# Cross-attention kernel: the query bias blocks copied by ScalarE, and another order of the set-up fills

### What is the reference?

```python
# layer 0, one head
q = x1 @ Wq.T + bq; k = x2 @ Wk.T + bk; v = x2 @ Wv.T + bv
attn = softmax(q @ k.T)
out = attn @ v
s = out @ W1.T + b1 + out @ W2.T + b2 + out @ W3.T + b3
x = gamma * (out * sigmoid(s)) + x1
# layer 1, 16 heads of 64
qh = heads(x @ wq + bq); kh = heads(ctx @ wk + bk); vh = heads(ctx @ wv + bv)
scores = qh / 8 @ kh.T + bias + graph_attn_bias
out = unheads(softmax(scores) @ vh) @ wo + bo + x
out = (out - mean) * rsqrt(var + 1e-6) * ln_g + ln_b
```

### What was edited?

The order of the set-up fills becomes keys, values, query fold, bias, stacked values; what follows stays. The wait for the second weight load moves from the query fold to the values. `query_bias()` moves from VectorE, where it stood just before the evacuation of `rb1`, to ScalarE, where it stands after the cast of the context and before the casts of the layer 1 weights. VectorE's context subtraction (`cT_lo`) moves from ahead of the `vT0` evacuations to ahead of the sums of biases.

```diff
-        SETUP = ([("kT0", i, "act") for i in range(DC)] + [("m", i, "act") for i in range(DC)] + [("rb0", 0, "dve")]
-                 + [("vT0", i, "dve") for i in range(DC)] + [("vvs", b, "dve") for b in range(NB)]
+        SETUP = ([("kT0", i, "act") for i in range(DC)] + [("vT0", i, "dve") for i in range(DC)]
+                 + [("m", i, "act") for i in range(DC)] + [("rb0", 0, "dve")] + [("vvs", b, "dve") for b in range(NB)]
...
-                loads = {"kT0": (ld_ctx_wk0, 16), "m": (ld_wqv0, 16)}
+                loads = {"kT0": (ld_ctx_wk0, 16), "vT0": (ld_wqv0, 16)}
...
                             copy(cT_hi, cT_sb).then_inc(cT_hi_ready, 1)
+                            query_bias()
                             for loaded, raw, hi in ((ld_wk, wk_sb, wk_hi), (ld_wv, wv_sb, wv_hi)):
...
+            def query_bias():
+                bq_view = bq_blk[:, :].rearrange("p (g n) -> p g n", g=STRIPS)
+                for h in range(2):
+                    ins = copy(bq_view[h * DK:(h + 1) * DK, :, h:h + STRIP + 3:STRIP + 2],
+                                        cols_sb[h * DK:(h + 1) * DK, C_BQ1:C_BQ1 + PAIRS].rearrange("p (g i) -> p g i", g=STRIPS))
+                ins.then_inc(bq_ready, 1)
...
-                    if what == "vT0" and n == 0:
+                    if what == "vvs" and n == 0:
                         dve.wait_ge(cT_hi_ready, 1)
                         v.tensor_tensor(cT_lo, cT_sb, cT_hi, ALU.subtract).then_inc(cT_lo_ready, 1)
-                    if what == "vvs" and n == 0:
                         sums_of_biases()
-                    if what == "rb1":
-                        query_bias()
...
-            def query_bias():
-                bq_view = bq_blk[:, :].rearrange("p (g n) -> p g n", g=STRIPS)
-                for h in range(2):
-                    ins = v.tensor_copy(bq_view[h * DK:(h + 1) * DK, :, h:h + STRIP + 3:STRIP + 2],
-                                        cols_sb[h * DK:(h + 1) * DK, C_BQ1:C_BQ1 + PAIRS].rearrange("p (g i) -> p g i", g=STRIPS))
-                ins.then_inc(bq_ready, 1)
```

### Where does the old version spend its time?

How to read it: one execution, slowest core, us unless ns; L and a number is a source line. 1 busy time by engine, 2 the same in 40 slices (tenths; PEclk the granted TensorE clock), 3 DMA queues, 4 the chain that set the end, 5 groups by cost and what they waited for, 6 DMA issues and landing times.

```text
span 396.8 us, 8215 instructions
## 1 busy us (share of the span) xinstructions
PE 380.7 (96%) x2688; PEld 354.4 (89%) x2688; DVE 293.9 (74%) x650; ACT 311.7 (79%) x1370; POOL 286.3 (72%) x281
## 2 busy tenths in 40 slices
PE   8987999999999999999999999999999999999994
PEld 6785979999999989999999889999999889999993
DVE  0954778788687777786887687868887677788875
ACT  3581666999988748999898568998979569989991
POOL 8662168579965896689865796688965895779863
PEclk9996999999999999999999999999999999999998
DMA  8774781226450170118440160136440230322001
GB/s 275 311 266 162 281 279 60 64 67 142 124 205 34 28 287 15 65 65 193 148 150 15 53 263 14 65 119 165 130 156 2 86 122 13 116 90 79 16 26 41
DMA packets 23684, 47.55 MB, mean 120 GB/s; under 512 B 10252, under 2 KB 14989, under 8 KB 23514
## 3 DMA queue, kind: packets, MB, share of 16 engines
q1 hardware_dynamic: 23264, 46.71, 36.0%
q10 hardware_dynamic: 378, 0.32, 0.3%
HBM read 40.28 MB, written 6.74 MB: 118 GB/s over the span
## 4 chain that ended last, share of the span: by engine, by line
PE 81%; DVE 7%; ACT 5%; POOL 3%; issue 3%; POOLq 0%; DVEq 0%; ACTq 0%
PE bank L357 22%; PE bank L358 21%; PE bank L359 21%; PE bank L523 8%; ACT attn L729 2%; PE bank L435 1%; ACT fs L760 1%; PE bank L469 1%; POOL xrow L1244 1%; POOL fs L1230 1%; PE bank L423 1%; PE bank L364 1%; PE bank L414 1%; ACT g_hi L710 1%; ACT pt_hi L749 1%
## 5 line engine op out<-in xcount | busy, mean ns | idle before, releaser
L760 ACT ACTIVATE fs<-fs,negmax 128x77 f32<-128x77 f32 x496 | 172.3, 354 | 17.1 <-DVE negmax L1008 12.5
L1230 POOL TENSOR_TENSOR fs<-fs,rsum 128x616 f32<-128x616 f32 x62 | 75.5, 1217 | 53.1 <-DVE rsum L1019 53.1
L760 ACT ACTIVATION_READ_ACCUMULATOR fs<-fs,negmax 128x1 f32 x496 | 95.5, 193 | 0.0
L1224 POOL TENSOR_TENSOR fs<-fs,rb 128x1232 f32<-128x1232 f32 x32 | 90.9, 2847 | 0.0
L357 PE MATMUL bank<-vo_hi,pt_hi 128*128 128x256 f32 x310 | 89.6, 289 | 0.0
L358 PE MATMUL bank<-vo_lo,pt_hi 128*128 128x256 f32 x310 | 86.7, 280 | 0.0
L359 PE MATMUL bank<-vo_hi,pt_lo 128*128 128x256 f32 x310 | 86.7, 280 | 0.0
L1003 DVE SCALAR_TENSOR_TENSOR fs<-fs,bank 128x462 f32<-128x462 f32 (+1 forms) x96 | 55.4, 578 | 30.7 <-PE bank L359 28.5
L357 PE MATMUL bank<-g_hi,x1T_hi 128*128 128x462 f32 (+1 forms) x192 | 71.8, 374 | 0.0
L358 PE MATMUL bank<-g_lo,x1T_hi 128*128 128x462 f32 (+1 forms) x192 | 67.1, 349 | 0.0
L359 PE MATMUL bank<-g_hi,x1T_lo 128*128 128x462 f32 (+1 forms) x192 | 66.9, 348 | 0.0
(11 more groups left out here) (164 smaller groups left out, 752.9 us busy)
## 6 DMA issues: line engine op xcount, KB each, us to landing
fs<-in_fside SPq DMA_DIRECT2D x32, 616.0 KB, 4.0
xT_sb<-in_xT SPq DMA_DIRECT2D x4, 1024.0 KB, 6.2
out<-work SPq DMA_DIRECT2D x32, 128.0 KB, 1.7
rb<-rb_rows SPq DMA_DIRECT2D x4, 616.0 KB, 5.8
xrow<-in_x SPq DMA_DIRECT2D x4, 512.0 KB, 5.0
xrow<-in_x SPq DMA_DIRECT2D x4, 384.0 KB, 3.2
blk_v_hi<-vh_parts SPq DMA_DIRECT2D x8, 154.0 KB, 4.6
blk_v_lo<-vh_parts SPq DMA_DIRECT2D x8, 154.0 KB, 4.8
```

Source lines behind the costliest of these rows:

```text
L760: ins = nc.scalar.activation(e, e, ACT.Exp, bias=negmax[:, s % 2, h:h + 1], accum_out=sums[:, s % 2, h:h + 1])
L1224: g_.tensor_tensor(f_slot(s), f_slot(s), rb1[:, :], ALU.add).then_inc(f_biased, 1)
L1230: g_.tensor_tensor(p, p, rsum[:, s % 2, h0:h1].unsqueeze(2).broadcast_to([P, h1 - h0, KEYS]), ALU.mult).then_inc(probs_ready, 1)
```

### How fast was the old version?

| | before |
|---|---|
| time, median of 3 runs | 398.21 us (397.23 to 398.71) |
| the profiled execution's own time | 398.71 us |
| its span | 396.8 us |
| mean granted TensorE clock | 0.987 |
| PE busy | 380.7 us (96% of the span) |
| DVE / ACT / POOL busy | 293.9 / 311.7 / 286.3 us |
| chain that ended last, PE's share | 81% |
| TensorE in the stretch 28.4 to 32.7 us | busy 0.00 us |
| DMA busy share, 35 to 40 / 44 to 50 / 50 to 60 us | 0.44 / 0.99 / 0.89 |
| first matmul of the first batch (line 423) | at 39.94 us |

### What did the forecast say?

TensorE was taken to bound the kernel, in the set-up too. Pause and clock, about 6.9 us, plus 0.5 us for the order, minus 0.7 us for the DMA, gave 6.7 us saved: 391.5 us, range 389.8 to 394.3 us.

### What happened to the run time?

The edit saved 1.6% of the run time.

The kernel after took 391.68 us (median, 390.74 to 391.81) against 398.07 us before (median, 397.23 to 398.71) on the same chip: ratio 0.9836, interval 0.9811 to 0.986. The profiled execution took 391.59 us with a span of 389.8 us, 7.0 us less than before, at a mean granted clock of 0.996. The profiled execution before is the slowest of its four, so the traces differ by somewhat more than the medians do (6.4 us).

The account below looks back on a forecast made before the run.

Parts of the forecast that it names:

- The pause: TensorE idle before the query bias fill, waiting for VectorE's two copies; copies made early by ScalarE remove all 4.30 us.
- The clock: Full clock behind the removed pause: about 1.1 us less in the bias fill, 1.5 us in the last four value fills.
- each copy as 1.25 us long: VectorE's two 64x8 copies into bq_blk: each said to take 1.25 us while a large GpSimd subtraction runs.
- The first mis-sized term: New fill order fills TensorE's waits for key and value evacuations; 0.5 us counted, as VectorE's sums and evacuations hold later fills.
- the half microsecond by which the copies delay the weight cast: ScalarE's query bias copies delay the weight casts by half a microsecond, mostly hidden behind a load.
- The second mis-sized term: Value stores come 7 us earlier, onto the input loads on the DMA; 0.7 us taken back.
- The slower side: Copies as slow on ScalarE (2.5 us) delay casts and subtractions; pause moves to key fills; 400.5 us; slower given 0.01.

### Why was the prediction right?

The time was forecast as 391.5 us and came out as 391.68 us. The mechanism was right: a pause of TensorE and the low clock behind it go, and a part is given back to the DMA. That the sum fits to 0.2 us is luck, as two of its terms were mis-sized and a third is uncertain by about a microsecond.

**The main cause: TensorE's pause of 4.3 us ahead of the bias fill, and the half clock behind it.** In the kernel before TensorE stood still until VectorE's two small copies of the query bias were done. The pause was forecast to go whole, and did: it was 4.31 us, and TensorE is busy 10.00 of the 10 us from 18 to 28 us now. With the copies moved to ScalarE and the order left alone the kernel took 394.08 us instead of 398.14 us; with the order alone changed 397.96 us. The copies are what made the kernel faster, and the order adds to it only together with them.

The clock was to give 2.6 us (1.1 us in the bias fill, 1.5 us in the matmuls of the last four value fills). In the two traces the stretch from the bias fill to the first energy matmul went from 7.24 to 4.68 us, 2.56 us less. With matmuls without use in the pause, and nothing else changed, that stretch took 4.69 us at a granted clock of 1.00, but the kernel took 396.56 us instead of 398.14 us, only 1.6 us less. The trace from which the term was read has an unusually long low clock: 0.987 granted over its span, against 0.994 or 0.995 in 21 of 25 later executions. In a trace with 0.994, behind a pause of 4.51 us, the stretch took 6.22 us, 1.5 us more than at full clock. The medians fit that: they differ by 6.4 us, the two traces by 7.0 us.

**What held the copies.** The forecast took each copy as 1.25 us long while GpSimd works. The first took 2.31 us and ended within 0.03 us of the end of GpSimd's 4.5 us instruction; the second took 0.17 us. What costs is the place of the copy in time, not the copy: made at the start of the set-up on VectorE, and again held there by two GpSimd memsets (1.39 and 1.93 us), the kernel still took 394.64 us. The mistake didn't touch the sum.

**The first mis-sized term: 0.5 us for the new order; it was 1.76 us ahead of the bias fill.** The new order removed TensorE's waits of 0.70 and 0.68 us for evacuations of keys and values, and brought it to the stacked values 1.8 us sooner after the key matmuls. The forecast counted only 0.5 us because VectorE's sums of biases would hold the later fills. Where the sums stay held, that step is right: with the order alone changed TensorE lost 1.5 us of the 1.8 us behind the stacked values. In the changed kernel they are not held for so long: the first sum took 0.41 us instead of 2.52 us, and TensorE lost nothing. The new order and ScalarE's 0.41 us of copies together make VectorE's addition start 0.34 us ahead of GpSimd's subtraction instead of 0.12 us behind it. With the order alone it started 0.09 us behind and took 2.59 us; with the copies alone, 1.08 us behind, 1.55 us. So the half microsecond by which the copies delay the weight cast, which the forecast counted as a small cost, was a gain.

**The second mis-sized term: 0.7 us taken back by the DMA; it was 1.6 us.** The direction was right. TensorE's first gate fill came 8.63 us earlier, the end 7.0 us. In between ScalarE waited 2.23 us for the last value store. The stores are queued behind two loads of 616 KB that start when GpSimd is through with its subtraction: 8.9 us ahead of the first store in the kernel before (32.41 and 41.32 us), 2.5 us in the changed one (30.36 and 32.87 us). With these two loads issued after the value loads the kernel took 390.15 us beside 392.42 us for the changed kernel, and its end came 8.5 us earlier than before, as did TensorE's energy matmuls. From the issue of the first value store to that of the first value load, which waits for the last store, it was 8.9 us before (41.32 to 50.24 us), 11.1 us after (32.87 to 44.01 us) and 8.5 us with the two loads moved (32.77 to 41.30 us). The forecast saw that the DMA engines were busy for only 0.44 of the time from 35 to 40 us before, but didn't add up the bytes: 1232 KB of tiles and 2464 KB of stores at the 377 GB/s of the stretch from 31.3 to 40.5 us after are some 10 us of full use, an estimate.

**The slower side** (slow copies on ScalarE that move the pause elsewhere) didn't come about: both copies together took 0.41 us there.

### What carries over to other kernels?

A small operation that stands between two engines' long ones can cost many times its own length: look at each of its records, not at the mean, and at what the record's end coincides with; then move it to where its inputs are ready and nothing holds it. A pause of TensorE costs its length and the low clock behind it, here 4.3 us and another 1.5 to 2.6 us. A single trace can come from an unusual execution: compare its time and its granted clock with the other executions before a term is read from it. When a stage comes forward by several microseconds, add up the bytes that now meet in it: here 1.6 of 8.6 us went to stores behind loads that nobody needed yet, and issuing those loads later brought them back.

### What did the runs show of the hardware?

- In the set-up, VectorE's copies and additions with all operands in SBUF, started behind a GpSimd instruction, ended with it or up to 0.3 us behind it: 64x8 copies of 2.31 us behind a subtraction, of 1.39 and 1.93 us behind memsets; additions of 77x256 took 1.48 to 2.59 us instead of 0.41 us, less the later they started behind the GpSimd instruction. Which came first was decided by a tenth of a microsecond: 0.09 and 0.12 us behind meant held for one whole GpSimd instruction, 0.34 us ahead meant not held at all. The copies were held by a GpSimd instruction that only writes as well as by one that reads; no addition ran beside one that only writes.
- Other VectorE instructions were not held: evacuations from PSUM ran beside the same subtractions in 0.53 to 0.54 us each (128x308), and two VectorE memsets of 32x256 beside a GpSimd memset in 0.27 us each. In the batches the reductions of 128x1232 from SBUF took 1.44 us with a GpSimd instruction under way as without one.
- The low clock behind a pause of TensorE was not of one length: behind 4.31 us the granted clock averaged 0.61 over the next 7.24 us, behind 4.51 us 0.73 over the next 6.22 us.
- The first weighty matmuls of a launch (eight records, line 397) took between 2.34 and 3.60 us from execution to execution, and moved everything behind them by about as much. In the two profiled executions compared above (398.71 and 391.59 us) they took 2.34 us each. That is part of the spread of each kernel's times, and single spans of these kernels can't be compared more closely.
